# A convolution that begins on half of the tokens, with the rest of the front run inside its steps

### What is the reference?

```python
x = x + tanh(g_xattn[0]) * L0_xattn(layernorm(x), k, fside, ctx, ctx, 8)
# inside: 32 groups (H = D // 16) of channels, outer products of the normed x and ctx,
# causal convolution over 512 positions of the feature axis with k[h], contraction with ctx,
# plus a skip term with one weight per token
x = x + tanh(g_ffn[0]) * L0_ffn(layernorm(x), W_up, W_gate, W_down)   # ternary weights
```

### Which lines change?

The tiles are taken by halves: slot0 numbers the first tile of each batch 0 to 7, the second 8 to 15. The first halves are normed and turned, and the convolution starts; as its step h works on tokens 8h to 8h+7 of each batch, steps 0 to 15 read only first tiles. In steps 0 to 7 VectorE norms one second tile, which TensorE turns in the following step and ScalarE (before: VectorE) copies out. In steps 1 to 16 one tile's skip term is made. In steps 17, 19, ... 31 one first tile is turned back and added. The ternary chunks run from step 8 (before: step 4), and their flags are made by ScalarE (Relu, then Sign) and no more by VectorE. The loops of the steps are unrolled. The seven last adds run among the first FFN norm's operations; the scalars of that FFN are made in step 18.

```diff
         def sp_stage0(sp):
...
+            load_x(0, 0)
+            load_x(0, 1)
+            sp_constants(sp)
+            load_toep(0)
             for k in range(KD):
                 sp.dma_start(cT[:, k, :, :], t["ctxT"][:, k]).then_inc(sig("ctxT_loaded"), 16)
...
+            load_toep(1)
+            load_x(1, 0)
+            load_x(1, 1)
+            load_skips(0)
+            load_skips(1)
...
         def pool_stage0(pool, pc):
...
+            def products(h):
+                for k in range(KD):
+                    if h == 0 and k == 0:
+                        pool.wait_ge(sig("ctxT_loaded"), 16 * KD)
+                        pool.wait_ge(sig("front_bank_free"), 1 + B)
+                    elif h >= 2 and k == 0:
+                        pool.wait_ge(sig("y_ready"), KD * (h - 1))
...
+            products(0)
+            for h in range(1, HC):
+                b = front0(h)
+                if b is not None:
+                    rstd(slot0(b, 1), 1, slot0(b, 1) + 1, sig("front_rstd"))
+                products(h)
+                if skip0(h) is not None:
+                    skip_product(h)
...
         def dve_stage0(dve, dc):
...
+            for h in range(HC):
+                nxt = front0(h + 1)
+                if skip0(h) is not None:
+                    skip_add(h)
+                if back0(h) is not None:
+                    conv_add(tile0(back0(h), 0), 4 * (h % 2) + 3)
+                conv_out(h, 0)
+                if nxt is not None:
+                    if nxt == 0:
+                        dve.wait_ge(sig("x_half_loaded"), 2 * 16)
+                    stats_of(nxt, 1)
+                if h == TERN0:
                     prep_dve(dve, dc, prep1, 1, None)
...
+                conv_out(h, 1)
+                if nxt is not None:
+                    dve.wait_ge(sig("front_rstd"), nxt + 1)
+                    apply_to(nxt, 1)
+                conv_out(h, 2)
+                if h >= TERN0:
+                    ternary(h)
+                if h == HC // 2 + 2:
+                    ffn_scalars(dc)
+                conv_out(h, 3)
+            conv_add(tile0(0, 1), LAST_BANK[0])
...
         def pe_stage0(pe):
...
+            for h in range(HC):
+                bank = 4 * (h % 2)
+                if skip0(h) is not None:
+                    b, t_ = skip0(h)
+                    pe.wait_ge(sig("skip_prod_ready"), h)
+                    pe.wait_ge(sig("y_drained"), h * KD + 3)
+                    nc.tensor.matmul(psum[:, bank + 2, :], skip_mat[:, t_, :], skip_prod[:, h % 2, :], start=True,
                                      stop=True).then_inc(sig("skip_ps_ready"), 1)
...
+                if front0(h) is not None:
+                    pe.wait_ge(sig("y_drained"), h * KD + 4)
+                    turn_in(front0(h), 1, bank + 3)
+                if back0(h) is not None:
+                    pe.wait_ge(sig("conv_reduced"), HC // 2)
+                    pe.wait_ge(sig("y_drained"), h * KD + 4)
+                    turn_back(back0(h), 0, bank + 3)
+                    backs += 1
+                pe.wait_ge(sig(f"toep_loaded{h % 2}"), 16 * (h // 2) + 16)
+                for m in range(KD):
+                    if h == TERN0 and m == 2:
+                        pe.wait_ge(sig("y_drained"), h * KD + 2 * KD)
+                        prep_pe(pe, 1, 3)
+                    pe.wait_ge(sig("kv_ready"), h * KD + m + 1)
+                    pe.wait_ge(sig("y_drained"), h * KD + m + 1)
+                    if m == 2 and skip0(h) is not None:
+                        pe.wait_ge(sig("skip_added"), 2 * TT + h)
+                    if m == 3 and h == TERN0 + 1:
+                        pe.wait_ge(sig("tables_ready"), 2)
+                    if m == 3 and front0(h) is not None:
+                        pe.wait_ge(sig("front_bank_free"), 1 + B + front0(h) + 1)
+                    if m == 3 and back0(h) is not None:
+                        pe.wait_ge(sig("conv_added"), backs)
...
         def act_stage0(act):
...
+            for h in range(1, B + 1):
+                turned_in(front0(h), 1, 4 * (h % 2) + 3)
+                for n in range(3):
+                    sums(3 * (h - 1) + n)
+            act.wait_ge(sig("tables_ready"), 2)
...
         def dve_stage12(dve, dc, conv_add):
...
+            for c in range(1, B):
+                if c == 2:
+                    norm_apply(dve, front_of_ffn(0), 0)
+                conv_add(tile0(c, 1), LAST_BANK[c])
+                if c in (4, 5):
+                    ffn_low(dve, c - 3, 0, c - 4)
```

More of the change, by code:

```diff
@@ L374, in build, with slot0, tile0, front0 @@
         CHUNKS0 = prep1[2]
-        LEAD0 = 2
         w0_flat = flat(area_a, 0, CHUNKS0 * CH)
-        flags0 = view(area_g, 0, [2, CH], F16)
+        xn0 = view(area_a, 16384, [NTILES, D])
+        flags0 = xn[:, 0].rearrange("p t d -> p (t d)").bitcast(BF16).rearrange("p (n c) -> p n c", n=2)
+        mats0 = xn[:, 1, 0, :]
+        skip_mat = mats0[:, 0:TT * P].rearrange("p (t n) -> p t n", t=TT)
+        block_mask = mats0[:, 256:384]
+        skip_col = mats0[:, 384:386]
+        stats0 = xn[:, 1, 1, 0:96].rearrange("p (n c) -> p n c", n=NTILES)
+        mv0 = xn[:, 1, 1, 96:128].rearrange("p (n c) -> p n c", n=NTILES)
+        rstd0 = xn[:, 1, 1, 128:144]
+        square_junk0 = stage.rearrange("p n c -> p (n c)")
+        TERN0 = 8
+        def slot0(b, t_):
+            return t_ * B + b
+        def tile0(b, t_):
+            return b * TT + t_
+        def front0(h):
+            return h - 1 if 1 <= h <= B else None
+        def skip0(h):
+            return divmod(h - 1, B)[::-1] if 1 <= h <= 2 * B else None
+        def back0(h):
+            return (h - 17) // 2 if h >= 17 and h % 2 else None
         def sp_constants(sp):
-            for name, n in (("front_bank_free", 1), ("skip_ps_ready", TT), ("skip_added", 2 * TT), ("y_ready", 2 * KD),
-                            ("y_drained", 2 * KD)):
+            for name, n in (("front_bank_free", 1), ("skip_added", 2 * TT), ("y_drained", 2 * KD)):
                 sp.sem_inc(sig(name), n)
-            for dst, src in ((ident[:, :], "c_ident"), (block_mask, "c_block"), (skip_col, "skip"), (gates[:, :], "gates")):
+            for dst, src in ((ident[:, :], "c_ident"), (block_mask, "c_block"), (skip_col, "skip"), (gates[:, :], "gates"),
+                             (sc[:, W0:W0 + KD], "wkv_w"), (sc[:, U0:U0 + KD], "wkv_u")):
                 a = t[src]
@@ L387, in sp_stage0, with load_x @@
         def sp_stage0(sp):
-            xd = t["x"].rearrange("(n p) d -> p n d", p=P)
-            for c in range(4):
-                sp.dma_start(X[:, c * 4:(c + 1) * 4, :], xd[:, c * 4:(c + 1) * 4, :]).then_inc(sig("x_loaded"), 16)
+            xd = t["x"].rearrange("(b t p) d -> p b t d", p=P, t=TT)
+            Xd = X[:, :, :].rearrange("p (b t) d -> p b t d", t=TT)
+            def load_x(t_, g):
+                sp.dma_start(Xd[:, 4 * g:4 * g + 4, t_, :], xd[:, 4 * g:4 * g + 4, t_, :]).then_inc(sig("x_half_loaded" if t_ else f"x_loaded{g}"), 16)
@@ new lines, in load_toep, with load_skips @@
+            def load_toep(h):
+                if h >= 2:
+                    sp.wait_ge(sig("y_ready"), KD * (h - 1))
+                sp.dma_start(toep[:, h % 2, :], t["toeplitz"][h]).then_inc(sig(f"toep_loaded{h % 2}"), 16)
+            cd = t["ctx"].rearrange("(b t p) d -> p b t d", p=P, t=TT)
+            def load_skips(q):
+                b, t_ = skip0(2 * q + 1)
+                if q >= 2:
+                    sp.wait_ge(sig("skip_added"), 2 * TT + 2 * q - 2)
+                sp.dma_start(ctx_nat[:, q % 2, :, :], cd[:, b:b + 2, t_, :]).then_inc(sig(f"ctx_nat_loaded{q % 2}"), 16)
@@ L398, in sp_stage0 @@
[L398 to L405, removed]
@@ L408, in pool_stage0 @@
-        def pool_stage0(pool, pc):
[L409 to L429, removed]
@@ L431, in dve_stage0 @@
-        def dve_stage0(dve, dc):
-            dve.wait_ge(sig("constants_loaded"), 64)
+            load_toep(1)
[3 more added lines that the diff above has]
+            load_skips(1)
+            for h in range(2, HC):
+                load_toep(h)
+                if h % 2 and 2 <= (h + 1) // 2 < B:
+                    load_skips((h + 1) // 2)
+                if h >= TERN0:
+                    j, pas, k, c = prep1[1][CHUNKS0 + h - TERN0]
+                    load_chunk(sp, j, prep1[0][k][0], c)
@@ new lines, in pool_stage0, with rstd, skip_product @@
+        def pool_stage0(pool, pc):
+            def rstd(first, n, wait, done):
+                pool.wait_ge(sig("front_stats"), wait)
+                pc.link(nc.gpsimd.tensor_tensor(rstd0[:, first:first + n], mv0[:, first:first + n, 1], eps16, ALU.add) if n == 4 else
+                        nc.gpsimd.tensor_tensor(rstd0[:, first:first + n], mv0[:, first:first + n, 1], eps_col[:, 0:n], ALU.add))
+                nc.gpsimd.tensor_tensor(rstd0[:, first:first + n], rstd0[:, first:first + n], half_pow[:, 0:n],
```

(191 more changed lines are left out.)

42 lines of the change are left out of this document (15 added, 27 removed).

### Where does the old version spend its time?

The page is one execution under the profiler, slowest core; times in us unless marked ns, Lnnn a source line. Parts: engine busy times, 40 slices in busy tenths (PEclk is TensorE's granted clock), DMA queues, the critical chain, the costliest instruction groups (busy, mean ns, idle before and its releaser), DMA issues.

```text
span 3438.0 us, 50056 instructions
## 1 busy us (share of the span) xinstructions
PE 2938.0 (85%) x18354; PEld 1708.0 (50%) x18354; DVE 2538.5 (74%) x4602; ACT 1663.7 (48%) x2597; POOL 955.8 (28%) x1357
## 2 busy tenths in 40 slices
PE   4999898884689899677788747999999999988998
PEld 2344566663344444355666523455555455544665
DVE  5699669999766666688888878777777777766333
ACT  3000144444345555248889974444454444455433
POOL 2566100000300000025767775222222222211000
PEclk7999999997799999899899968999999999999999
DMA  7233111212211011110000021000000000021000
GB/s 266 81 92 92 41 56 61 62 50 73 57 26 32 23 26 47 53 38 7 1 1 2 9 93 55 1 7 7 1 7 7 1 7 7 1 65 37 13 18 18
DMA packets 52643, 132.51 MB, mean 39 GB/s; under 512 B 6416, under 2 KB 19536, under 8 KB 51152
## 3 DMA queue, kind: packets, MB, share of 16 engines
q1 hardware_dynamic: 43216, 96.11, 9.2%
q10 hardware_dynamic: 9216, 33.56, 3.2%
HBM read 119.03 MB, written 4.19 MB: 36 GB/s over the span
## 4 chain that ended last, share of the span: by engine, by line
PE 50%; DVE 24%; issue 12%; ACT 10%; POOL 3%; DMA 1%; DVEq 0%; SPq 0%; POOLq 0%; ACTq 0%
PE psum L1106 10%; PE psum L517 8%; ACT area_g L2149 4%; PE psum L2074 4%; PE psum L2604 3%; PE psum L2563 3%; PE psum L668 3%; PE psum L2588 2%; PE psum L2573 2%; PE psum L1955 2%; DVE area_a L1713 2%; PE psum L2095 2%; PE psum L1361 2%; PE psum L1342 2%; DVE xn L2861 1%
## 5 line engine op out<-in xcount | busy, mean ns | idle before, releaser
L2149 ACT ACTIVATE area_g<-area_a 128x2048 bf16<-128x2048 f32 x168 | 334.7, 1997 | 33.3 <-POOL area_a L2018 24.0
L2074 PE MATMUL psum<-area_c,ident_bf 128*128 128x128 bf16 x3328 | 231.1, 234 | 97.6 <-DVE area_c L2183 97.5
L172 POOL TENSOR_TENSOR rstd<-mean_var,eps_col 128x2 f32<-128x2 f32 x65 | 21.3, 327 | 1048.3 <-DVE mean_var L590 565.0
L517 PE MATMUL psum<-area_b,area_g 128*128 128x512 f32 x640 | 279.1, 599 | 3.9 <-DVE x_stream L455 2.4
L2074 PEld LDWEIGHTS psum<-area_c,ident_bf 128*128 128x128 bf16 x3328 | 216.2, 106 | 122.9 <-DVE area_c L2183 116.0
L2563 PE MATMUL psum<-area_b,stage 128*128 128x512 f32 (+1 forms) x512 | 237.4, 546 | 0.0
L668 PE MATMUL psum<-xT_high,area_a 128*128 128x256 f16 x1024 | 235.2, 278 | 1.4 <-DVE xT_low L605 1.4
L668 PE MATMUL psum<-xT_low,area_a 128*128 128x256 f16 x1024 | 234.9, 279 | 0.0
L2854 DVE TENSOR_REDUCE small<-psum 128x1 f32<-128x384 f32 (+1 forms) x256 | 158.4, 619 | 70.4 <-PE psum L2564 68.3
L2715 ACT ACTIVATE xn<-psum,small 128x384 f32<-128x384 f32 (+1 forms) x256 | 163.8, 640 | 96.1 <-DVE small L2854 95.9
L2480 POOL TENSOR_TENSOR small<-small,half_pow 128x4 f32<-128x4 f32 x96 | 131.7, 1371 | 273.9 <-DVE small L2801 273.9
(11 more groups left out here) (412 smaller groups left out, 7645.3 us busy)
## 6 DMA issues: line engine op xcount, KB each, us to landing
stage<-in_w ACTq DMA_DIRECT2D x24, 512.0 KB, 4.4
stage<-in_w SPq DMA_DIRECT2D x24, 512.0 KB, 3.6
area_g<-in_toeplitz SPq DMA_DIRECT2D x32, 256.0 KB, 2.6
area_b<-in_ctxT SPq DMA_DIRECT2D x15, 512.0 KB, 3.8
area_b<-area_b SPq DMA_DIRECT2D x24, 256.0 KB, 3.7
stage<-in_ctxT SPq DMA_DIRECT2D x9, 512.0 KB, 3.9
x_stream<-in_x SPq DMA_DIRECT2D x4, 1024.0 KB, 9.0
area_c<-in_ctxT SPq DMA_DIRECT2D x4, 1024.0 KB, 15.7
```

The source lines that it names most:

```text
L517: last = nc.tensor.matmul(psum[:, 4 * par + m, :], toep[:, par, (m - k) * P:(m - k + 1) * P], kv[:, par, k, :], start=(k == 0), stop=(k == m))
L2074: last = nc.tensor.matmul(psum[:, 1, t_ * P:(t_ + 1) * P], identb[:, :], above5[:, t_, c * P:(c + 1) * P], start=(c == 0), stop=(c == KE - 1))
L2149: nc.scalar.activation(junk5[t_], z5[b % 3][:, t_, :], ACT.Sign, bias=fine5[:, par, t_:t_ + 1], scale=-1.0, accum_out=signs5[:, t_:t_ + 1] ...
```

### How long did it take before?

| what | value |
|---|---|
| time, median of 3 runs | 3439.24 us (3435.51 to 3440.72) |
| the profiled execution's span | 3438.0 us |
| mean granted TensorE clock | 0.944 |
| PE busy | 2938.0 us (85%) |
| DVE busy | 2538.5 us (74%) |
| ACT busy | 1663.7 us (48%) |
| POOL busy | 955.8 us (28%) |
| chain that ended last, by engine | PE 50%, DVE 24%, issue 12%, ACT 10% |

### Did it help?

The edit saved 1.5% of the run time.

The changed kernel took 3388.51 us (median of 4 runs, 3387.98 to 3388.90) against 3439.82 us for the kernel before (4 runs): 51.3 us less, a ratio of 0.9852 (95% interval 0.9838 to 0.9866). The prediction was 3395, in a range of 3378 to 3415.

What follows compares the result with a forecast made beforehand. The prediction took TensorE to bound the stage once the convolution runs, with a serial front before it. Its terms, -73 +23 +14 +2 -10, gave -44 us, so 3395 us, range 3378 to 3415.

Steps and rivals of the forecast that it cites:

- The start moves from 97 to 24 us, 73 us sooner: Before step 0: only eight tiles need norming and turning, so the first convolution matmul comes at 24 us, 73 us sooner.
- Moved matmuls cost the loop 23 us: On TensorE inside the loop: 16 skip matmuls, 8 turns in and 8 turns back add 23 us.
- GpSimd's chain adds 1.8 us to each of steps 1 to 8, 14 us: Rstd, four products, then skip product take 11.7 us against 9.9 of TensorE work: 8 times 1.8, 14 us.
- Step 8 waits 1 to 2 us more for the weight sums than the pause before: At step 8 the weight scale waits for ScalarE's last sums, 1 to 2 us more than before; counted as +2.
- the sum: The forecast's total over start, moved matmuls, GpSimd wait, step 8 and end: -73 +23 +14 +2 -10 = -44 us.
- the loop's +39: The forecast's additions inside the loop: 23 us of moved matmuls, 14 of GpSimd wait, 2 at step 8.
- The end gives 10 us: Between the loop and the first FFN matmul: eight tiles added earlier and seven adds filled into waits save 10 us.
- The rival on the slower side: Steps 0 to 16: VectorE or GpSimd 3 us late, half clock after pauses, 14 us a step; slower had chance 0.03.

### Why was the prediction right?

The main cause: the convolution, which bounds the stage on TensorE, begins at 22.6 us instead of 97.0, because only eight of the 16 norms and turns and none of the 16 skip terms run ahead of it. The steps take 39.3 of these 74.5 us back, and the end of the stage is 10.7 us shorter, so the first FFN matmul comes 45.9 us sooner (357.5 against 403.4); the kernel took 3388.5 instead of 3439.8 us.

Point by point:

- "The start moves from 97 to 24 us, 73 us sooner": 22.6 us, 74.5 sooner. Right. The last to arrive is the transposed context: GpSimd's first product waited 7.70 us for it and began at 21.4.
- "Moved matmuls cost the loop 23 us": right, 2 us too large. A skip matmul shifts what follows by 0.86 to 0.97 us and a turn by 0.43, together about 21 us.
- "GpSimd's chain adds 1.8 us to each of steps 1 to 8, 14 us": right in kind, too large by a third. The steps took 11.24 us, predicted 11.7; TensorE waited eight times for the skip product, 1.85 us once and 1.09 or 1.10 us seven times, 9.5 us in all. With the skip product put first in GpSimd's round the steps took 9.91, step 0 1.8 us less, and the first FFN matmul came 12.2 us sooner; the kernel took 3375.8 us. So the change as made gives away 12 to 15 us.
- "Step 8 waits 1 to 2 us more for the weight sums than the pause before": the pause was 5.69 us, and VectorE waited 4.30 us of it for the last sum. Behind it TensorE ran at a granted clock of 0.50, the lower of the levels 1.2 and 2.4 GHz, until about 128.2, 4.9 us. In the kernel before TensorE stood for 4.5 us at this point (133.3 to 137.8, two tiny matmuls in it) and then ran at 0.50 until 142.5. About right.
- Missing in the sum: steps 9 to 16 take 10.13 us where their matmuls fill 9.44 (8.58 and the skip matmul's 0.86). In these steps the skip add on VectorE (x_stream from two SBUF tiles) takes 1.66 us instead of 0.75, as GpSimd's products run at the same time, and TensorE waits 0.45 us for it. With what the hand-over costs beside that it is 8 times 0.69, 5.5 us. That the loop's +39 came out as forecast is therefore in part luck: the GpSimd wait was 4.5 us smaller and the matmuls 2 us cheaper than forecast, and this wait of 5.5 us, put at nothing, made up for it.
- "The end gives 10 us": 10.7. With it put back alone the kernel took 3395.7 us and the first FFN matmul came 6.2 us later: the end was 9.4 us longer, the loop 3.4 us shorter by its eight turns back. The other 1.3 us of the 10.7 are chiefly the FFN's scalars, which before stood between the adds and the norm and now are made inside the loop.
- The rival on the slower side (each step 3 us late, half clock after each pause, 14 us a step) did not come: the pauses were 1.09 us in steps 1 to 7 and 0.45 us in steps 9 to 16, the granted clock stayed at 1.00 through both stretches, and the steps took 11.24 and 10.13 us.
- Not in the sum: 5.0 us behind the first FFN matmul, where the diff leaves only the last adds and a few waits. This part took 3034.6 us before, 3029.6 after, and 3022.4 to 3029.5 in four further kernels that differ from the changed one only ahead of it or in those adds. The first FFN's first matmuls ran about 2.8 us at a clock of 0.50 after the change and about 5.3 us before it, which is 1.3 us of it. The rest stays open. The forecast of 44 us less thus stands against 45.9 at the first FFN matmul and 51.3 in total.

What of the change does the work? The strongest rival to "it starts on half of the tokens" was that the front was merely badly chained. Both have a part, and in the change as it was made the half has the smallest. At the first FFN matmul, from 403.4 before:

| kernel | step 0 begins | loop us | first FFN matmul | total us |
|---|---|---|---|---|
| whole front ahead, in the new manner | 88.7 | 281.4 | 381.6 | 3410.6 |
| skip terms in the steps, all turns ahead | 43.4 | 309.0 | 364.4 | 3389.5 |
| as changed: half of the turns in the steps too | 22.6 | 323.0 | 357.5 | 3388.5 |
| as changed, but GpSimd makes the skip product first | 22.4 | 311.4 | 345.3 | 3375.8 |

21.8 us come without any overlap: a quicker front (8.3), a shorter end even with its turns paid (7.7), and a loop that stands 0.79 us while the weight scale is made instead of 4.5 and keeps its clock (5.8).

17.3 us come from moving the skip terms under the steps. Most of that is a load hidden, not arithmetic: ahead of the loop the skip terms had waited 14.2 us for context tiles, which had only two buffers. If all of this wait went, the move would be worth some 3 us (an estimate from these rows; a front with more buffers was not run).

Starting on half of the tokens brings 6.9 us at this point, and none that the total shows: a head start of 20.8 us was bought with 13.9 us of slower steps. But that is its worth with GpSimd's order as it was made. With the skip product first, the start on half of the tokens reaches the first FFN matmul 19.1 us sooner than the kernel with all turns ahead (345.3 against 364.4) and ends 13.6 us sooner (3375.8 against 3389.5; the runs do not overlap), and its steps 1 to 7 are no slower than with all turns ahead (9.91 against 10.14 us). With all turns ahead TensorE never waited for the skip product, so the other order has nothing of this kind to give there, though it was not run.

### What carries over to other kernels?

When work is moved from ahead of a loop into it, the loop's bounding engine pays for its share of it, and the loop's chain for every hand-over. Price both before counting the head start: here 74.5 us sooner was 35 us net. Then look at the one wait that each step now begins with: the order of two operations on GpSimd, which was busy 43.8 of 77.3 us in these steps, was worth 12 us. A start on half of the tokens that seemed to bring almost nothing brought 19 us at the end of the stage once this order was right, so a move should be judged after its hand-overs are in order.

### What did the runs show of the hardware?

VectorE's skip add, x plus gate times product, reads two SBUF tiles. By its line in the kernel after:

```profile
L547 DVE SCALAR_TENSOR_TENSOR x_stream<-area_g,gates,x_stream x16: 752/1656/1677, 36.7 to 205.2; 128x512 f32<-128x512 f32 x16
```

The three numbers are the least, middle and greatest ns. It takes 752 ns while GpSimd is idle (steps 1 to 7) and about 1660 when GpSimd's products run beside it (steps 8 to 16). With all turns ahead of step 0 it was about 1660 in every step, since the products then run at that time in all of them. The adds of the turned tiles, whose first input is in PSUM, stayed at 740 ns among the same products. The Trainium skill, page "SBUF — State Buffer", section "Who interferes with whom", says that a VectorE instruction with two SBUF inputs contends with a GpSimd instruction that reads SBUF, and one with at most one such input, outside certain fast modes, does not; these rows agree.

A pause of 1.09 us in each of steps 1 to 7 left the granted clock at 1.00, and so did one of 0.45 us in steps 9 to 16. After the 5.69 us pause of step 8 it was 0.50 until about 128.2, some 4.9 us. A pause of 2.62 us, in the kernel with all turns ahead of step 0, was followed by a drop too, but a later one: the matmuls resumed at 130.9, and the clock was 1.00 until 132, 0.50 from 132.5 to 135.5 and 1.00 again from 136. The stretches of the kernel after, from and to in us and their length; then the busy times of PE, PEld, DVE, ACT and POOL; then the granted clock, the DMA share and GB/s:

```profile
36.20:113.50 77.30, 69.67 (x178) 30.57 (x176) 57.88 (x91) 27.73 (x49) 43.78 (x50) 1.00 0.62 191
123.30:126.50 3.20, 3.15 (x6) 1.63 (x7) 2.28 (x13) 1.43 (x2) 0.00 (x0) 0.50 0.94 356
126.50:131.90 5.40, 5.40 (x12) 2.37 (x11) 2.57 (x3) 2.98 (x3) 0.00 (x0) 0.84 0.03 12
...
132.00:213.00 81.00, 77.36 (x177) 32.73 (x176) 70.18 (x88) 17.64 (x16) 45.29 (x39) 1.00 0.28 91
```
